# Centring the second attention read by the row sums of its sigmoids, read by rows in two parts, with the router one step later

### Which function is being tuned?

```python
x = x + tanh(g_xattn[0]) * softmax_attention(layernorm(x), ctx, mask)
x = x + tanh(g_ffn[0])   * moe0(layernorm(x))        # 8 experts, top 2, gelu, 1024 hidden
x = x + tanh(g_xattn[1]) * sigmoid_read(layernorm(x), ctx)
x = x + tanh(g_ffn[1])   * moe1(layernorm(x))        # 64 experts, top 6, silu, 176 hidden, and a shared expert

def sigmoid_read(Q, ctx):       # Q, ctx: (8, 128, 256)
    s = sigmoid(einsum('bdn,bdm->bnm', Q, ctx) / sqrt(128))   # 256 x 256 per sample
    return einsum('bvn,bnm->bvm', ctx, s)                     # 128 x 256 per sample

def moe1(x):
    logits = x @ gate_w.T                 # softmax, top 6, renormalised
    routed = sum_e comb[e] * (silu(x @ w1[e].T) @ w2[e].T)
    g, u = split(x @ shared_gate_up.T)
    return routed + (silu(g) * u) @ shared_down.T
```

### What was edited?

The sigmoid's ScalarE instruction now also writes its row sums (`accum_out`), in place of two VectorE reductions. VectorE makes 256 times each sigmoid less its row sum, and this times `ctx_tg_mean` (the scaled context over 256) gives the turned read with its mean taken out. It is added onto `x_low` (x less its mean) turned, in two PSUM banks, so the product that spread the mean and the subtraction after it are gone; a plain copy for each half gives `xc_t`. The read by rows is split: the product of the first half of the sigmoids stands ahead of the turned products, the other behind them. The router's product stands behind the first part of the shared expert and not ahead of it. One of two filling products ahead of the scores is left out.

```diff
-WARM_START, WARM_SOFTMAX0, WARM_NORM2 = 8, 1, 2
+WARM_START, WARM_SOFTMAX0, WARM_NORM2 = 8, 1, 1
...
                 for c in range(SH_CHUNKS):
                     for k in range(KD):
+                        if part == 0 and c == 0:
+                            pe.wait_ge(xc_ready, 2 + k)
...
-            def gather_turned(k):
-
-                for h in range(KD):
-                    m = nc.tensor.matmul(ps_up[0][:, h * S:(h + 1) * S], score1[:, k, h * P:(h + 1) * P],
-                                         ctx_tg[:, k, :], start=False, stop=k == KD - 1 and h == KD - 1)
-                return m
+            def gather_rows(k):
+
+                pe.wait_ge(score1_ready, k + 1)
+                return nc.tensor.matmul(ps_m[:, 0:D], ctx_tg[:, k, :], score1[:, k, :], start=False, stop=k == KD - 1)
...
             nc.tensor.matmul(ps_m[:, 0:D], ident[:], xs, start=True, stop=False)
+            keep_warm(WARM_NORM2)
+            pe.wait_ge(x_low_ready, 1)
             for h in range(KD):
-                nc.tensor.matmul(ps_up[0][:, h * S:(h + 1) * S], xs[:, h * P:(h + 1) * P], ident[:], start=h == 0,
-                                 stop=False)
-
-            pe.wait_ge(var_ready, 3)
-            nc.tensor.matmul(ps_o[0][:, 0:S], mean_var[:, 0:1].broadcast_to([P, P]), ident[:], start=True, stop=False)
-            keep_warm(WARM_NORM2)
+                nc.tensor.matmul(ps_up[1 - h][:, 0:S], x_low[:, h * P:(h + 1) * P], ident[:], start=True, stop=False)
...
             pe.wait_ge(ctx_tg_ready, 1)
-            pe.wait_ge(score1_ready, 1)
-            gather_turned(0)
-            for k in range(KD):
-                pe.wait_ge(sums_ready, k + 1)
-                m = nc.tensor.matmul(ps_o[0][:, 0:S], score_sum[:, k:k + 1].broadcast_to([P, P]),
-                                     ctx_tg_mean[:, k, :], start=False, stop=k == KD - 1)
-            m.then_inc(mean_spread, 1)
-            pe.wait_ge(score1_ready, KD)
-            gather_turned(1).then_inc(x_turned, 1)
-            for k in range(KD):
-                m = nc.tensor.matmul(ps_m[:, 0:D], ctx_tg[:, k, :], score1[:, k, :], start=False, stop=k == KD - 1)
-            m.then_inc(read1_done, 1)
-            pe.wait_ge(xc_ready, 2)
+            gather_rows(0)
+            for k in range(KD):
+                pe.wait_ge(centred_ready, k + 1)
+                for h in range(KD):
+                    m = nc.tensor.matmul(ps_up[1 - h][:, 0:S], score1_c[:, k, h * P:(h + 1) * P], ctx_tg_mean[:, k, :],
+                                         start=False, stop=k == KD - 1)
+                    if k == KD - 1:
+                        m.then_inc(x_turned, 1)
+            gather_rows(1).then_inc(read1_done, 1)
+            up_shared_part(0)
             pe.wait_ge(gate1_in, 16)
             gate(1)
-            up_shared_part(0)
             spread_deviation(3)
             up_shared_part(1)
...
-                nc.scalar.activation(score1[:, k, :], ps_turn[k][:, 0:D], ACT.Sigmoid, scale=float(S) ** -0.5
-                                     ).then_inc(score1_ready, 1)
+                nc.scalar.activation(score1[:, k, :], ps_turn[k][:, 0:D], ACT.Sigmoid, scale=float(S) ** -0.5,
+                                     accum_out=score_sum[:, k:k + 1]).then_inc(score1_ready, 1)
...
-                nc.vector.tensor_reduce(score_sum[:, k:k + 1], score1[:, k, :], AX_X, ALU.add).then_inc(sums_ready, 1)
-
-
-            dve.wait_ge(mean_spread, 1)
-            link(nc.vector.tensor_copy(mean_on_all[:], ps_o[0][:, 0:S]))
-            dve.wait_ge(x_turned, KD + 1)
-            nc.vector.tensor_tensor(xc_t[:], ps_up[0][:, 0:D].rearrange("p (k s) -> p k s", k=KD),
-                                    mean_on_all[:].unsqueeze(1).broadcast_to([P, KD, S]), ALU.subtract
-                                    ).then_inc(xc_ready, 1)
+                nc.vector.tensor_scalar(score1_c[:, k, :], score1[:, k, :], float(D), score_sum[:, k:k + 1], ALU.mult,
+                                        ALU.subtract).then_inc(centred_ready, 1)
+            for h in range(KD):
+                dve.wait_ge(x_turned, KD + 1 + h)
+                nc.vector.tensor_copy(xc_t[:, h, :], ps_up[1 - h][:, 0:S]).then_inc(xc_ready, 1)
```

More of the change, by code:

```diff
@@ L110, in flamingo_kernel @@
         rstd_on_all = sb("rstd_on_all", [P, S])
-        mean_on_all = sb("mean_on_all", [P, S])
         x_low = sb("x_low", [P, D])
@@ L144, in flamingo_kernel @@
         score1 = sb("score1", [P, KD, D])
+        score1_c = sb("score1_c", [P, KD, D])
         logits = sb("logits", [P, E0])
@@ L181, in flamingo_kernel @@
         const_ready, vec, gains_ready = (sem(n) for n in ("const_ready", "vec", "gains_ready"))
-        mean_done, xc_ready, var_ready, rstd_ready, xt_ready, sums_ready = (
-            sem(n) for n in ("mean_done", "xc_ready", "var_ready", "rstd_ready", "xt_ready", "sums_ready"))
+        mean_done, xc_ready, var_ready, rstd_ready, xt_ready, centred_ready = (
+            sem(n) for n in ("mean_done", "xc_ready", "var_ready", "rstd_ready", "xt_ready", "centred_ready"))
         xn_ready = [sem(f"xn_ready{k}") for k in range(KD)]
@@ L186, in flamingo_kernel @@
             sem(n) for n in ("rows_turned", "ctx_turned", "ctx_rows_ready", "gain_ready", "gain_spread", "probs_g_ready"))
-        x_turned, x_kept, mean_spread, rstd_spread = (
-            sem(n) for n in ("x_turned", "x_kept", "mean_spread", "rstd_spread"))
+        x_turned, x_kept, rstd_spread = (sem(n) for n in ("x_turned", "x_kept", "rstd_spread"))
         x_low_ready, gate_ready, act_scaled = (
@@ L776, in _ @@
             link(nc.vector.tensor_copy(rstd_on_all[:], ps_b[:, 0:S]))
-            dve.wait_ge(xc_ready, 2)
+            dve.wait_ge(xc_ready, 1 + KD)
             for k in range(KD):
```

### What did one profiled run look like?

One profiled execution on the slowest core, in us unless ns is written; L12 is line 12 of the kernel. 1 busy time (PEld: TensorE's weight loads), 2 busy tenths in 40 slices (PEclk: granted clock), 3 DMA queues, 4 the chain that ended last, 5 costly groups with the idle time before them and its releaser, 6 DMA issues.

```text
span 148.6 us, 2934 instructions; the slowest of 8 cores (147.9 to 148.6 us)
## 1 busy us (share of the span) xinstructions
PE 143.0 (96%) x1110; PEld 136.3 (92%) x1110; DVE 111.3 (75%) x197; ACT 92.6 (62%) x169; POOL 5.1 (3%) x15
## 2 busy tenths in 40 slices
PE   7979999999999999979999999999999999999992
PEld 8869999989999999977999999999999999999992
DVE  0447999878898687867689987776777776777762
ACT  3147966656767768387659876556666556666330
POOL 2101400000000000010100000000000000000000
PEclk9999999999999999999999999999999999999999
DMA  3999999999999999999999999999999999300001
GB/s 116 241 289 322 331 342 326 326 333 353 342 324 368 326 327 333 335 346 351 329 342 349 337 337 326 309 340 337 309 329 355 335 331 352 149 0 0 4 0 35
DMA packets 6509, 41.74 MB, mean 281 GB/s; under 512 B 728, under 2 KB 1248, under 8 KB 1760
## 3 DMA queue, kind: packets, MB, share of 16 engines
q1 hardware_dynamic: 6336, 41.36, 83.7%
q10 hardware_dynamic: 160, 0.20, 0.4%
HBM read 41.42 MB, written 0.13 MB: 280 GB/s over the span
## 4 chain that ended last, share of the span: by engine, by line
PE 70%; DMA 19%; SPq 5%; DVE 2%; ACT 1%; issue 1%; DVEq 0%; ACTq 0%
PE ps_up L297 34%; DMA sh_down_sb<-in_w_sh_down 19%; PE ps_o L334 14%; PE ps_o L336 7%; PE ps_up L265 3%; SPq L229 2%; SPq L230 2%; PE ps_up L309 2%; PE ps_o L323 1%; PE ps_o L325 1%; PE ps_o L324 1%; SPq L221 1%; PE ps_up L357 1%; DVE sh_split L613 1%; PE ps_m L453 1%
## 5 line engine op out<-in xcount | busy, mean ns | idle before, releaser
L297 PE MATMUL ps_up<-xt,weights_sb 128*128 128x128 f32 x592 | 71.8, 275 | 0.0
L297 PEld LDWEIGHTS ps_up<-xt,weights_sb 128*128 128x128 f32 x592 | 69.1, 192 | 0.9
L608 DVE TENSOR_TENSOR split<-weights_sb,split 128x1024 fp32r<-128x1024 f32 x38 | 46.3, 1220 | 1.4 <-ACT split L482 1.1
L482 ACT ACTIVATE split<-weights_sb 128x1024 fp32r<-128x1024 f32 x38 | 40.0, 1057 | 3.1 <-DMA weights_sb<-in_w_pairs 3.1
L334 PE MATMUL ps_o<-split,hid_hi 128*128 128x512 f32 x84 | 32.0, 415 | 0.0
L618 DVE TENSOR_TENSOR hid_lo<-hid,hid_hi 128x512 fp32r<-128x512 f32 (+1 forms) x38 | 26.0, 685 | 1.0 <-ACT hid_hi L492 0.5
L515 ACT ACTIVATE act_sb<-ps_up 128x512 f32<-128x512 f32 x21 | 12.5, 596 | 19.3 <-PE ps_up L297 19.3
L504 ACT ACTIVATE hid<-ps_up,packed 128x128 f32<-128x128 f32 x60 | 17.1, 370 | 11.2 <-PE ps_up L297 11.2
L679 DVE TENSOR_TENSOR hid<-act_sb,comb_t 128x512 f32<-128x512 f32 x21 | 14.5, 692 | 12.8 <-ACT act_sb L515 12.8
L336 PE MATMUL ps_o<-split,hid_lo 128*128 128x256 f32 x84 | 23.5, 280 | 0.0
L323 PE MATMUL ps_o<-split,hid_hi 128*128 128x256 f32 x68 | 20.4, 300 | 0.0
(11 more groups left out here) (152 smaller groups left out, 85.6 us busy)
## 6 DMA issues: line engine op xcount, KB each, us to landing
weights_sb<-in_w_pairs SPq DMA_DIRECT2D x37, 1024.0 KB, 27.8
sh_up_sb<-in_w_sh_up SPq DMA_DIRECT2D x1, 768.0 KB, 29.2
weights_sb<-in_w_first SPq DMA_DIRECT2D x1, 512.0 KB, 6.0
weights_sb<-in_w_last SPq DMA_DIRECT2D x1, 512.0 KB, 23.5
sh_down_sb<-in_w_sh_down SPq DMA_DIRECT2D x1, 384.0 KB, 28.4
packed<-in_pack ACTq DMA_DIRECT2D x1, 190.0 KB, 3.6
packed<-in_pack SPq DMA_DIRECT2D x1, 128.0 KB, 3.4
out_x<-x_rows SPq DMA_DIRECT2D x1, 128.0 KB, 1.7
```

The source lines that it names most:

```text
L297: m = nc.tensor.matmul(dst[:, c * S:(c + 1) * S], up_of(v)[:, k, c * P:(c + 1) * P], (xr_t if v == 0 else xt)[:, k, :], start=k == 0, stop ...
L482: nc.scalar.activation(split[:, v % SPLIT_SLOTS, 0, :], down_of(v), ACT.Copy).then_inc(w_hi, 1)
L608: nc.vector.tensor_tensor(split[:, slot, 1, :], down_of(v), split[:, slot, 0, :].bitcast(F32), ALU.subtract).then_inc(w_lo, 1)
```

### What were the times without the change?

| | |
|---|---|
| time, median of 3 runs | 150.52 us (150.35 to 150.89) |
| span of the profiled execution, slowest core | 148.6 us (cores 147.9 to 148.6) |
| PE busy | 143.0 us, 96% |
| DVE busy | 111.3 us, 75% |
| ACT busy | 92.6 us, 62% |
| chain that ended last: PE, DMA | 70%, 19% |

### Did it help?

Run time stayed within half a per cent, down by 0.22%.

| | before | changed |
|---|---|---|
| time, median of 18 runs | 150.51 us (150.34 to 151.21) | 150.24 us (150.06 to 150.60) |
| ratio to before | | 0.9978, 95% interval 0.9970 to 0.9985 |
| span of the profiled execution, slowest core | 148.6 us | 148.3 us |
| from the statistics of x after the first layer to the first down product of the shared expert | 14.05 us | 13.65 us |
| from the same statistics to the last update of x | 80.32 us | 79.91 us |

The kernel is faster by 0.22%, or 0.33 us by the ratio (0.23 to 0.45 us). The two last rows of the table are distances between starts of instructions, as medians of the eight cores. They are alike on every core to 0.05 us, while the point where they begin lies anywhere from 64.9 to 65.7 us.

The account below looks back on a forecast made before the run. It took TensorE as the limit between the expert layers from the first sigmoid on: 0.60 us for the removed product less 0.05 to 0.1 for copies saves about 0.5 to 0.55 us, giving 149.97 us, range 149.4 to 150.5.

Parts of the forecast that it names:

- TensorE limits this stretch and a saving reaches the end: Between the expert layers: TensorE is the limit from the first sigmoid on, with over 20 us of its work left afterwards.
- the removed product is worth 0.60 us: Behind the scores: taking out the product that spreads the read's mean removes 0.60 us of TensorE's chain.
- VectorE's centring of the sigmoids hides under TensorE's products: Second read: centring, about 0.38 us per half; the second ends near 69.3 us, while TensorE is busy until 69.5.
- nothing is gained or lost ahead of the scores: Ahead of the scores: x_low's turning starts at about 66.75 us, takes about 0.45 us and just fits before 67.37.
- xt is ready just inside the shared products: Before the next expert products: rstd's copy for xt put at 73.7 us, shared products ending near 73.85, against 74.46 before.
- The row sum in the sigmoid: Sigmoids on ScalarE: unpriced; if each lengthens by 0.2 us, the wait for the second centring takes back some 0.3 us.
- the router only changes places with the shared part: Behind the read: the router's product moves behind the first shared part, with no TensorE work saved or added.
- these copies holding TensorE by 0.05 to 0.1 us: Second row product: copies of xc_t, 0.29 us each, run under it; the last may hold TensorE by 0.1 us.
- 0.54 for faster by over 0.3%: Whole kernel: the case of a gain above 0.3%, given a chance of 0.54.
- the 0.3% that was given 0.38: Whole kernel: the case of a time within 0.3% of the kernel before, given a chance of 0.38.

### Why was the prediction right in direction and too large in size?

**The main cause.** From the first product of the second read on, TensorE is what the stretch between the layers waits for, and the change takes one product out of its path, the one that spread the mean of the read. With that product alone left out of the kernel before, the kernel took 149.95 us against 150.51 us, and the first down product of the shared expert came 0.60 us earlier. The change as a whole brought it 0.40 us earlier (13.65 us after the statistics of x, 14.05 before), and the kernel took 150.24 us, ratio 0.9978 (0.9970 to 0.9985). Two waits gave the rest back: 0.60 less 0.10 for the read of the row sums out of ScalarE's accumulator and less 0.11 for xt (the normalised x, turned, which the next expert products take) is 0.39 us.

**That TensorE limits this stretch and a saving reaches the end: right.** The distance from the statistics to the last update of x fell by 0.41 us in the changed kernel and by 0.61 us with the product left out, as much as at the head of the second layer to 0.01 us. The granted clock was 1.00 on all cores in the stretch from 64 to 75 us in both traces, which is the level of 2.4 GHz.

**That the removed product is worth 0.60 us: right in the sum, wrong in what it is.** It was read as work. With the sums taken from the activation in the kernel before, the same product took 0.45 us. The other 0.15 us was a wait for VectorE's second reduction (0.43 us each), which the chain shows as part of the product. The change removes both, so the figure held.

**That VectorE's centring of the sigmoids hides under TensorE's products: right, thanks to the order.** The two centrings took 0.79 us in all and TensorE did not wait for either. With both products of the read by rows behind the turned ones the kernel took 150.54 us, the time before, and TensorE waited for the first centring. With the row sums of the changed kernel made by VectorE reductions it took 150.78 us, slower than before.

**That nothing is gained or lost ahead of the scores: right.** The first scores started 1.73 us after the statistics in both kernels, though the turning of x_low (x less its mean) now waits for x_low. It took 0.71 us in the chain and not the 0.45 us forecast, which moved nothing.

**That xt is ready just inside the shared products: wrong, by 0.11 us.** This is the step that failed. The prediction had xt ready 8.06 us after the statistics (73.7 us in the trace before) and the shared products ending 0.15 us behind it. xt came nearly when forecast, at 8.10 us (73.84 us on the profiled core), but it was held against the wrong time. The wait for xt stands ahead of the next weight load too, and a weight load is issued under the products before it. In the kernel before it began at 74.19 us, 0.1 us ahead of its product (74.29) and 0.27 us ahead of where the chain has the shared products end (74.46). In the changed kernel the chain has them end at 74.05 us, so the load was due at 73.78 and began at 73.89. What set the time of xt is VectorE's order. It had to wait 1.12 us for the router's later product, then find the maximum (0.23 us) and the exponent's shift (0.21 us), and began the copy of rstd at 73.03 us, while the product that puts rstd on all partitions had ended at 72.72. Without the 0.23 us maximum xt was ready 0.26 us earlier, the load was 0.11 us ahead of its product again, and the first down product of the shared expert came at 13.54 us in place of 13.65. The Trainium skill has both halves of this in "TensorE: Matmul & The Clock Gate", section "Architectural detail: the array is 16× 32×32, not 1× 128×128": TensorE's queue can pull weight loads ahead of running matmuls, while ScalarE's and VectorE's are strictly first in, first out. The trace agrees on both, by the load 0.1 us early before and 0.01 us early in the changed kernel, and by the copy of rstd standing behind the router's maximum.

**The row sum in the sigmoid: left out of the sum, and worth 0.10 us.** The prediction named it as the unpriced term, with 0.2 us for each sigmoid as a risk. ScalarE then runs a second instruction, which reads the sum out of the accumulator. It is indeed 0.20 us long, but it begins 0.28 us after the start of a sigmoid of 0.39 us, under its end, and the next sigmoid starts 0.43 us after the start of the first, as before. So it cost 0.10 us once, at the first read product, and nothing for the second half. In exchange it saves a VectorE reduction of 0.43 us for each half. The Trainium skill, in "VectorE: DVE Perf Modes", section "Rules for kernel authors", calls the reduction VectorE's slowest operation and advises to consider restructuring where it stands on a hot path. The rows agree in the order, not in a large distance: the reduction took 0.42 us and the centring of the same tile 0.35 us where each ran alone.

**That the router only changes places with the shared part: wrong, the move is worth 0.10 us.** With the router put back ahead of the shared part the changed kernel took 150.31 us, which its time does not tell from 150.24, and the first down product of the shared expert came 0.10 us later. The router in front waits 0.22 us for the copies of the centred x, the router behind costs 0.12 us by xt. The prediction had these copies holding TensorE by 0.05 to 0.1 us. They held it by about 0.05 us, an estimate from two rows: the first shared part took 1.39 us in the chain, and 1.34 us where two products of the read by rows covered the copies. But it took 1.39 us in the kernel before too, behind the router, so this took nothing from the difference.

**The number.** The forecast was 149.97 us, in a range of 149.4 to 150.5, with 0.54 for faster by over 0.3%. The time of 150.24 us lies in the range, but the gain is 0.22% and so within the 0.3% that was given 0.38. The sum was 0.5 to 0.55 us, the product's 0.60 less the copies. With the two waits in place of the copies it is 0.39 us, inside the measured 0.23 to 0.45 us.

### What carries over to other kernels?

Where one engine works without gaps, taking an instruction out of its chain is worth that instruction's row (0.60 us here), a wait inside the row included. But look at what the other engines deliver next, because the stretch becomes shorter and a delivery that came in time becomes the wait. Its deadline is the weight load ahead of the product, where the wait stands ahead of both. Sums that the activation can write are cheaper than a reduction on another engine when the chain passes through them. Here they came 0.10 us later than the plain sigmoid, where two reductions of about 0.42 us made the changed kernel 0.53 us longer. And work that needs no centring, put first, hides the centring. When a product is moved back, see which in-order engine has its consumer ahead of something more urgent.

### What did the runs show of the hardware that was not expected?

- A ScalarE activation that also writes row sums shows as two records, the activation (0.39 us) and an accumulator read (0.20 us). The second begins 0.28 us after the start of the first, ahead of its end. What waits for the pair starts 0.10 us later than behind a plain one, and the distance to the next activation stays 0.43 us.
- A step of the chain can hold a wait. The mean's product showed 0.60 us with a late operand and 0.45 us without, and no "issue" piece stood beside it.
- A weight transfer that lands late reached the read through ScalarE's order. On one core of one run its split of weights began at 66.41 us in place of about 65.6, and the first shared product was 0.46 us later than on the other cores (5.91 us after the statistics, 5.45 on them).
